# Norm 1 in the transposed layout of host-laid inputs, with its means spread over the partitions by TensorE, and a fill with an order of its own over all PSUM banks

### What does this kernel compute?

```python
h = max(layernorm(x), 0)
agg = (adj @ h) / max(sum(adj, -1), 1e-6)
x = x + relu(concat([h, agg], 2) @ W.T)
h = max(layernorm(x), 0)
q, k, v = (h @ Wq.T + bq, h @ Wk.T + bk, h @ Wv.T + bv)      # 8 heads of 32
attn = softmax(q @ k.T * 32**-0.5 * (adj + adj), -1)
x = x + (attn @ v) @ Wo.T + bo
```

### What does the change do?

The host lays a second copy of x with features on the partitions (`xt`, 256 KB a batch). Norm 1 subtracts the node's mean from `xt` and applies the ReLU there; the factor 1/std, which is positive, is taken out of the ReLU and put into the self part (a scale on ACT) and into the rows of the transposed adjacency matrix (POOL). The means come from the statistics of x and are spread over the partitions by two transpositions of a broadcast column; in the first four batches a product with a constant matrix makes them instead. The four transpositions and the two halves of the normalisation on DVE go. The fill is written out in an order of its own on every engine, with its own order of loads, and some of its results go to the banks of scores, transposed attention and context. In the steady order `neighbour_input_lo` moves from step 3 to step 4, and the loads of one iteration are xt, adjt, x.

The diff, cut to its core (code that was only moved into a function is left out):

```diff
-WARM_FIRST, WARM_PRODUCT, WARM_SECOND = 11, 5, 6
+WARM_FIRST, WARM_MEANS, WARM_NEIGHBOURS, WARM_QUERIES = 10, 6, 5, 4
...
-            for c in range(-AHEAD, 2 * FIRST_PAIR):
+            for c in range(2 * FIRST_PAIR):
                 iteration((0, c))
...
+        def front_bank(kind, m):
+            early_banks = {("nbr", 0): ps_s[0], ("nbr", 1): ps_s[1],
+                           ("q", 0): ps_s[0], ("q", 1): ps_ctx,
+                           ("y2t", 0): ps_t[0], ("y2t", 1): ps_t[0],
+                           ("mean", 1): ps_t[0], ("mean", 3): ps_t[1]}
+            usual = {"self": 0, "v": 0, "out": 0, "nbr_in": 1, "nbr": 1, "q": 1, "k": 2, "y2t": 2, "mean": 2}
+            if isinstance(m[0], int) and (kind, m[1]) in early_banks:
+                return early_banks[kind, m[1]]
+            return ps_front[usual[kind]]
...
 # SP
+            def load_xt(m):
+                wait_count(sp, s_h1t_lo, m, 1, -1)
+                pass_waits(sp, s_passed)
+                sp.dma_start(xt_sb[m[1] % 2][:, :, :], batch_of(xt, m)).then_inc(s_xt[m[1] % 2], 16)
...
+            def fill():
+                load_xt(number(0))
+                load_weights(s_w_nbr, (w_raw[:, W0 + T:WQ, :], w0[:, T:, :]))
+                load_x(number(0))
+                load_adjt(number(0))
+                load_weights(s_w_self, (w_raw[:, W0:W0 + T, :], w0[:, :T, :]))
+                load_xt(number(1))
+                load_adjq(number(0))
...
+                load_xt(number(2))
+                copy_mask(number(0))
+                load_adjt(number(2))
+                load_xt(number(3))
+                copy_mask(number(1))
+                load_adjq(number(2))
...
+                stacks(number(0))
...
 # PE
+            def first_means(m):
+                wait_dma(pe, s_xt, m)
...
+                for c in range(T):
+                    last = mm(front_bank("mean", m)[:, 0, :], mean_of_rows[:, :], xt_sb[m[1] % 2][:, c, :],
+                              start=(c == 0), stop=(c == T - 1))
+                last.then_inc(s_row_mean, 1)
+            def means(m):
+                wait_count(pe, s_mv1, m, 1, 1)
+                wait_count(pe, s_h2t_lo, shifted(m, -2), 1, 1)
+                for t in range(T):
+                    last = nc.tensor.transpose(front_bank("mean", m)[:, 0, t * P:t * P + P],
+                                               mv1[:, t, 0:1].to_broadcast([P, P]), ident[:, :])
+                last.then_inc(s_row_mean, 1)
+            def fill():
+                pe.wait_ge(s_ident, 2)
+                warm(WARM_FIRST)
+                first_means(number(0))
+                warm(WARM_MEANS)
+                first_means(number(1))
+                neighbour_input(number(0))
+                self_product(number(0))
+                warm(WARM_NEIGHBOURS)
+                neighbours(number(0))
+                neighbour_input(number(1))
+                self_product(number(1))
+                first_means(number(2))
+                neighbours(number(1))
+                second_norm_transposed(number(0))
+                output_bias()
+                warm(WARM_QUERIES)
+                queries(number(0))
+                keys(number(0))
+                neighbour_input(number(2))
+                self_product(number(2))
+                first_means(number(3))
+                values(number(0))
+                neighbours(number(2))
+                second_norm_transposed(number(1))
+                scores(number(0), 0)
...
                     if g == 6 and there(i, 4):
-                        wait_count(pe, s_y1, m, 1, 1)
-                        transposed(ps_front[2], y1).then_inc(s_y1t, 1)
+                        means(shifted(i, 4))
...
 # ACT
+            def self_copy(m):
...
+                for t in range(T):
+                    last = nc.scalar.activation(self_part[:, t, :], front_bank("self", m)[:, t, :], ACT.Identity,
+                                                scale=rstd1[:, t:t + 1])
+            def first_norm_hi(m):
+                wait_count(act, s_centred, m, 1, 1)
...
+                nc.scalar.activation(h1t[0][:, :, :], xt_sb[m[1] % 2][:, :, :], ACT.Relu)\
...
 # DVE
+            def centre(m):
+                wait_count(dve, s_row_mean, m, 1, 1)
+                wait_dma(dve, s_xt, m)
+                v.tensor_tensor(xt_sb[m[1] % 2][:, :, :], xt_sb[m[1] % 2][:, :, :],
+                                front_bank("mean", m)[:, 0, :].unsqueeze(1).to_broadcast([P, T, N]), ALU.subtract)\
+                 .then_inc(s_centred, 1)
...
+                    if g == 4 and there(i, 3):
+                        neighbour_input_lo(shifted(i, 3))
...
-                        normalised(y1, x_sb[m[1] % 2], mv1, rstd1).then_inc(s_y1, 1)
...
+                    if g == 6 and there(i, 4):
+                        centre(shifted(i, 4))
...
 # POOL
+            def adjacency_scaled(m):
...
+                for t in range(T):
+                    last = gp.tensor_scalar(adjt_sb[m[1] % 2][:, t, :], adjt_sb[m[1] % 2][:, t, :],
+                                            rstd1[:, t:t + 1], 0.0, ALU.mult, ALU.add)
...
+                    if g == 5 and there(i, 4):
+                        adjacency_scaled(shifted(i, 4))
...
 # host
+        "xt": np.ascontiguousarray(x.reshape(B, P, T, T, P).transpose(0, 4, 3, 2, 1)).reshape(B, P, T, N),
```

More of the change, by code:

```diff
@@ L257, in iteration @@
                 if there(i, 4):
[L258 to L271, removed]
-                if there(i, 1):
[L273 to L281, removed]
-                if there(i, 2):
[L283 to L289, removed]
+                    load_xt(shifted(i, 4))
+                    load_adjt(shifted(i, 4))
+                    load_x(shifted(i, 4))
+                if there(i, 1):
+                    stacks(shifted(i, 1))
+                if there(i, 2):
+                    copy_mask(shifted(i, 2))
+            fill()
             run(sp, iteration)
@@ L365, in output_bias, with weights_there, keys @@
                   .then_inc(s_bias_ready, 1)
-            pe.wait_ge(s_ident, 2)
-            warm(WARM_FIRST)
+            def weights_there(split):
+                pe.wait_ge(s_w_hi, min(split, 5))
+                pe.wait_ge(s_w_lo, split)
+            def keys(m):
+                wait_count(pe, s_h2t_lo, m, 1, 1)
+                if at_start(m, 0):
+                    weights_there(4)
+                    wait_count(pe, s_centred, number(2), 1, 1)
+                elif at_start(m, 1):
+                    wait_count(pe, s_k_lo, number(0), 1, 1)
+                elif there(m, 2):
+                    wait_count(pe, s_centred, shifted(m, 2), 1, 1)
+                product(front_bank("k", m), W, h2t, first_s=WK).then_inc(s_k, 1)
@@ new lines, in queries, with self_product @@
+            def queries(m):
+                wait_count(pe, s_h2t_lo, m, 1, 1)
+                if at_start(m, 0):
+                    weights_there(3)
+                    wait_count(pe, s_l0_sum, number(0), 1, 1)
+                elif at_start(m, 1):
+                    pe.wait_ge(s_bias_copied, 1)
+                else:
+                    bank_read(pe, (s_l0_sum, shifted(m, 1)), (s_q_lo, shifted(m, -1)))
+                product(front_bank("q", m), W, h2t, first_s=WQ).then_inc(s_q, 1)
+            def self_product(m):
+                if at_start(m, 0):
+                    weights_there(2)
+                wait_count(pe, s_h1t_lo, m, 1, 1)
+                if isinstance(m[0], int) and m[1] in (1, 2):
+                    wait_count(pe, s_self_copied, shifted(m, -1), 1, 1)
+                else:
+                    bank_read(pe, (s_added, shifted(m, -5)), (s_v_copied, shifted(m, -3)))
+                product(front_bank("self", m), h1t, W, first_m=W0).then_inc(s_self, 1)
@@ new lines, in neighbour_input @@
+            def neighbour_input(m):
+                if at_start(m, 0):
+                    weights_there(1)
+                wait_count(pe, s_h1t_lo, m, 1, 1)
+                if isinstance(m[0], int) and m[1] in (1, 2):
+                    wait_count(pe, s_nbr_in_lo, shifted(m, -1), 1, 1)
+                elif at_start(m, 3):
+                    wait_count(pe, s_l0_sum, number(2), 1, 1)
+                elif there(m, -2):
+                    wait_count(pe, s_q_lo, shifted(m, -2), 1, 1)
+                product(front_bank("nbr_in", m), h1t, W, first_m=W0 + T).then_inc(s_nbr_in, 1)
@@ new lines, in neighbours, with values @@
+            def neighbours(m):
+                wait_count(pe, s_nbr_in_lo, m, 1, 1)
+                wait_count(pe, s_at_hi, m, 1, 1)
+                wait_count(pe, s_at_lo, m, 1, 1)
+                product(front_bank("nbr", m), at, nbr_in).then_inc(s_nbr, 1)
+            def values(m):
+                if at_start(m, 0):
+                    weights_there(5)
+                wait_count(pe, s_h2t_lo, m, 1, 1)
+                bank_read(pe, (s_self_copied, shifted(m, 2)),
+                              (s_added, shifted(m, -3)),
```

(181 more changed lines are left out.)

414 lines of the change are left out of this document (188 added, 226 removed).

### Where does the old version spend its time?

How to read it: one execution, slowest core, us unless ns; L and a number is a source line. 1 busy time by engine, 2 the same in 40 slices (tenths; PEclk the granted TensorE clock), 3 DMA queues, 4 the chain that set the end, 5 groups by cost and what they waited for, 6 DMA issues and landing times.

```text
span 630.4 us, 21351 instructions
## 1 busy us (share of the span) xinstructions
PE 605.4 (96%) x5554; PEld 563.7 (89%) x5554; DVE 536.5 (85%) x2149; ACT 534.0 (85%) x1606; POOL 457.6 (73%) x1000
## 2 busy tenths in 40 slices
PE   7688999999999999999999999999999999999986
PEld 6587899999999999999999999999999999998764
DVE  4778899898998888899888899998889899897762
ACT  3237999888989898898989888998988898988994
POOL 3336887877777787777778777777787877776672
PEclk8989999999999999999999999999999999999989
DMA  5146566666665565666555665655566665544550
GB/s 200 68 98 179 143 175 154 174 153 154 177 155 148 152 167 150 166 167 157 151 150 158 157 175 150 165 150 151 152 169 161 152 166 155 152 120 124 135 118 35
DMA packets 50997, 94.30 MB, mean 150 GB/s; under 512 B 9233, under 2 KB 9234, under 8 KB 50962
## 3 DMA queue, kind: packets, MB, share of 16 engines
q1 hardware_dynamic: 50962, 93.89, 57.2%
HBM read 26.74 MB, written 8.39 MB: 56 GB/s over the span
## 4 chain that ended last, share of the span: by engine, by line
PE 87%; DVE 4%; ACT 4%; issue 2%; SPq 1%; DMA 1%; POOL 1%; POOLq 0%; DVEq 0%; ACTq 0%
PE ps_front L304 48%; PE ps_t L313 17%; PE ps_s L331 9%; PE ps_ctx L353 9%; PE ps_front L313 4%; ACT probs L491 2%; SPq L238 1%; DVE y L611 1%; DVE stats L595 0%; DMA adjq_sb<-adjq 0%; POOL probs L804 0%; DMA mask<-adjq_sb 0%; DVE ctxt_lo L743 0%; DVE masked L624 0%; DVE nbr_in_lo L717 0%
## 5 line engine op out<-in xcount | busy, mean ns | idle before, releaser
L804 POOL TENSOR_SCALAR probs<-probs,inv_sum 128x256 f32<-128x256 f32 x512 | 243.3, 488 | 34.6 <-DVE inv_sum L634 34.3
L491 ACT ACTIVATE probs<-masked,neg_max 128x256 f32<-128x256 f32 x512 | 258.1, 516 | 4.6 <-POOL neg_max L795 4.2
L624 DVE CUSTOM_DVE_ANT_0 masked<-ps_s,mask 128x256 f32<-128x256 f32 x512 | 194.5, 418 | 34.9 <-PE ps_s L331 31.2
L313 PE MATMUL ps_t<-ident,probs 128*128 128x128 f32 x1024 | 134.9, 274 | 1.9 <-ACT attn_t_last L506 1.0
L313 PEld LDWEIGHTS ps_t<-ident,probs 128*128 128x128 f32 x1024 | 116.3, 141 | 3.3 <-POOL probs L804 2.4
L331 PE MATMUL ps_s<-kq_stack 96*128 96x256 f32 x512 | 114.8, 306 | 2.6 <-DMA kq_stack<-kq 1.9
L795 POOL TENSOR_SCALAR neg_max<-row_max 128x2 f32<-128x2 f32 x256 | 56.1, 223 | 74.5 <-DVE row_max L624 42.1
L491 ACT ACTIVATION_READ_ACCUMULATOR probs<-masked,neg_max 128x1 f32 x512 | 105.6, 206 | 0.0
L506 ACT ACTIVATE attn_t_first<-ps_t 128x512 f32<-128x512 f32 x128 | 75.8, 592 | 33.6 <-PE ps_t L313 33.6
L331 PEld LDWEIGHTS ps_s<-kq_stack 96*128 96x128 f32 x512 | 78.4, 191 | 4.6 <-DVE row_max L624 3.3
L506 ACT ACTIVATE attn_t_last<-ps_t 128x512 f32<-128x512 f32 x128 | 78.3, 613 | 0.5 <-PE ps_t L313 0.5
(11 more groups left out here) (78 smaller groups left out, 1564.1 us busy)
## 6 DMA issues: line engine op xcount, KB each, us to landing
kq_stack<-kq SPq DMA_DIRECT2D x384, 128.0 KB, 2.4
x_sb<-x SPq DMA_DIRECT2D x32, 256.0 KB, 2.7
adjt_sb<-adjt SPq DMA_DIRECT2D x32, 256.0 KB, 2.8
adjq_sb<-adjq SPq DMA_DIRECT2D x32, 256.0 KB, 2.7
mask<-adjq_sb SPq DMA_DIRECT2D x32, 256.0 KB, 2.3
out<-out_sb SPq DMA_DIRECT2D x32, 256.0 KB, 2.7
w_raw<-w SPq DMA_DIRECT2D x2, 256.0 KB, 3.5
w_raw<-wq SPq DMA_DIRECT2D x1, 256.0 KB, 4.8
```

The costliest lines, as they stand in the source:

```text
L313: last = nc.tensor.transpose(dst[:, f, t * P:t * P + P], src[:, t, f * P:f * P + P], ident[:, :])
L491: last = nc.scalar.activation(probs[p][:, t, :], masked[p][:, t, :], ACT.Exp, bias=neg_max[:, p, t:t + 1], scale=SCALE2, accum_out=row_sum ...
L624: last = v.tensor_tensor_reduce(out=masked[p][:, t, :], in0=ps_s[g % 2][:, t, :], in1=mask[m][:, t, :], scale=1.0, scalar=LOWEST, op0=ALU. ...
L804: last = gp.tensor_scalar(probs[p][:, t, :], probs[p][:, t, :], inv_sum[:, p, t:t + 1], 0.0, ALU.mult, ALU.add)
```

### How long did it take before?

| what | value |
|---|---|
| median of 3 runs | 631.06 us (629.89 to 631.44) |
| profiled execution, own time | 632.49 us |
| its span | 630.4 us |
| PE busy | 605.4 us (96%) |
| PE weight loads busy | 563.7 us (89%) |
| VectorE (DVE) busy | 536.5 us (85%) |
| ScalarE (ACT) busy | 534.0 us (85%) |
| GpSimd (POOL) busy | 457.6 us (73%) |
| DMA | 94.30 MB, mean 150 GB/s |

### Faster or slower?

Change in run time: +1.1%.

The changed kernel takes 637.44 us (median of 4 runs, 636.59 to 641.65) beside 631.25 us for the kernel before (4 runs). The ratio is 1.0111, 95% interval 1.0061 to 1.0162: it is slower by 1.1%. The profiled execution took 638.09 us and its span is 636.3 us, 5.9 us longer than before.

The account below looks back on a forecast made before the run. TensorE (PE) alone was taken to set the steady part's time, while in the fill it waits on other engines and loads. 631 - 5 (steady part) - 12 (fill) = 614 us, 8 times in 10 between 605 and 624.

Parts of the forecast that it names:

- Nobody overtakes PE, but the slack of DVE and ACT shrinks, so I count 5 us: Steady part: TensorE (PE) stays the limit despite work added on VectorE (DVE), ScalarE (ACT) and GpSimd; gain 5 us, not 6.
- The gain of the steady part itself: Steady part, norm 1: two fewer transpositions at 0.11 us each in some 28 batches give 6 us, counted as 5 us.
- The fill's term: First 64 us: 27 us lost by TensorE; the new order and earlier loads win under half of it, 12 us.
- The way to a slower kernel that was named: Loop: norm 1's late VectorE and ScalarE steps make TensorE wait 0.7 us in 28 iterations, 20 us lost, 634 us; slower 0.06.

### Why was the prediction wrong?

The main cause of the slower time is the order of GpSimd's work in the loop. GpSimd (POOL) works through its list in order. The new norm 1 adds a scaling of the adjacency matrix there, 0.94 us a batch, ahead of its split (1.9 us), and the row maxima of head 7 stand behind both; ScalarE cannot start that head's exponential without them and stood 1.4 us for them in each batch (35.5 us between 96 and 560 us). Some 0.3 us of the 1.4 are the maxima's own pass, 0.52 us long where it was 0.19, beside a VectorE pass of the new norm 1. In addition norm 2's factor 1/std was moved ahead of the maxima of head 2, and GpSimd stood 2.1 us a batch there for VectorE's statistics. ScalarE, 90% busy, had no room for the wait. By the waits of the profile its later results reached VectorE late (0.5 us a batch at the queries), and TensorE stood 0.74 us a batch for a remainder that VectorE makes, at the end of that chain. A batch took 18.68 instead of 18.27 us, 10.5 us over 26 batches. Putting the factor back alone brought 18.46 us a batch (629.95 us in all); putting the maxima of head 7 ahead of the split as well brought 18.08 us and 621.78 us, with every instruction of the new norm 1 still there and TensorE busy for all of the 464 us again. With the factor put back and the scaling left out of the loop instead, the batch took 18.08 us too (621.36 us in all). The factor's move together with that of the neighbour input's remainder, made in the kernel before, left its batch at 18.27 us: they cost time in the loop only together with the new norm 1.

Point by point:

- The step that failed is the sentence "Nobody overtakes PE, but the slack of DVE and ACT shrinks, so I count 5 us". It took 1 us off the gain of 6 us for everything that the change adds on the other engines, judging GpSimd by its busy share (78% before, two passes more) and ScalarE by the same. Instead of that 1 us the loop lost 16 us over 26 batches, 0.63 us in each. A share says how much work fits; it does not say what stands behind a pass in the queue. The trace of before held the warning: the maxima of head 7 began 0.23 us ahead of the exponential that needs them and take 0.19 us, and GpSimd worked without a gap of over 0.1 us from the place of the new pass up to them, so that 0.94 us ahead of them could not be free. The move of norm 2's factor was not weighed at all.
- The gain of the steady part itself was right in mechanism and size: two transpositions fewer at 0.11 us each, put at 5 us after the deduction. With GpSimd's order mended, TensorE is busy without a gap again and a batch is 0.19 us under before, 5 us over 26 batches.
- The fill's term was over twice too large. The start of the kernel was to win 12 us, just under half of the time that TensorE lost there; the first output came 5.4 us earlier (76.42 against 81.83 us). The first scores did come 10 us earlier (35.4 against 45.3 us), but half of that was given back before the first output: from 48 to 64 us TensorE issued 87 instructions at a granted clock of 0.79, where it had issued 109 at 1.00. Before, the clock had been lowered earlier, to 0.89 in two of the four stretches of 16 us; over the first 64 us it is 0.95 in both kernels. In the two kernels with the batch at 18.08 us the first output came 4.9 us (maxima ahead of the split) and 3.9 us (scaling left out) earlier than before, so what is left of the fill's gain does not hang on the loop's fault. What gave the rest back was read from the traces only and not isolated.
- The way to a slower kernel that was named had nearly the right loss and the wrong road; a slower kernel had a chance of 0.06. It let norm 1's new steps on VectorE and ScalarE hold up TensorE for 0.7 us a batch; the loss against the batch without the fault was 0.6 us, but it came over GpSimd. That its 634 us lie near the measured 637.44 is partly luck: it lost 20 us and won 17, where the loop's fault cost 16 us and fill and transpositions together won some 10. Putting the remainder that TensorE waited for one step earlier on VectorE removed that wait and gained nothing (18.74 us a batch).

The Trainium skill (Perfetto Trace Analysis, section Optimization Strategies) advises, where the matmul engine waits for others, to optimize the engines that block the critical path. This case agrees as far as the place goes: GpSimd was busy for 80% of the loop and blocked it, and 18.68 became 18.08 us by two changes of its order, without any of its work taken away.

### What carries over to other kernels?

Before work is added to an engine with idle time, look in its order for what stands behind the new pass, and for how early that result is ready today against the moment its reader starts; this margin, not the busy share, is the room. A wait shown at the bottleneck can be the end of a chain: moving the thing waited for removed the wait and none of the time, and the source was found by following the chain back to the engine that was busy with something nobody needed yet while another waited for its next result. A result that others wait for, however small (0.2 us in the kernel before), belongs ahead of a long pass that nobody needs yet.

### What did the runs show of the hardware that was not expected?

The granted clock fell from 48 to 60 us of the changed kernel, though not after every stretch in which TensorE had little to do. Some of its stretches of 4 us in the fill:

```profile
36.00:40.00 4.00, 1.54 (x11) 1.34 (x12) 3.84 (x15) 1.05 (x3) 2.38 (x5) 1.00 0.93 207
40.00:44.00 4.00, 4.00 (x37) 4.00 (x36) 2.78 (x15) 3.69 (x13) 1.01 (x3) 1.00 0.71 225
...
48.00:52.00 4.00, 1.44 (x10) 1.11 (x10) 3.81 (x19) 2.94 (x10) 3.12 (x8) 0.93 0.92 203
52.00:56.00 4.00, 3.82 (x18) 3.82 (x19) 2.44 (x11) 2.05 (x7) 4.00 (x10) 0.50 0.82 179
56.00:60.00 4.00, 4.00 (x27) 4.00 (x26) 2.84 (x12) 3.58 (x12) 2.82 (x6) 0.71 0.17 66
```

After the stretch from 48 us, in which TensorE was busy for 1.44 us, the next one ran at 0.50, which is the lower of its two levels (1.2 GHz), and brought 18 instructions, where 4 us in the loop of the kernel before bring 38 (4364 in 464 us). That thin stretch was in effect paid twice, once idle and once at half the clock. After the stretch from 36 us, with 1.54 us, the clock stayed at 1.00 and the next one brought 37. What made the difference is not shown here.

GpSimd's small pass lasted longer beside a VectorE pass with both operands in SBUF. From 96 to 560 us of the changed kernel the maxima of head 7 met VectorE's remainder of norm 1 (h1t_lo, from xt_sb and h1t_hi) in all of 24 batches, took 0.51 to 0.53 us instead of 0.19, and ended 0.05 us after it each time. That VectorE pass in turn began beside the second pass of GpSimd's split (at_lo, from adjt_sb and at_hi in SBUF) and ended 0.55 us after it each time, however early it had begun: it took 0.68 to 0.80 us, and 1.01 to 1.05 us with the maxima ahead of the split, where it began earlier against it. In the kernel before, where the remainder read one operand from PSUM, all of its 26 passes took 0.68 us. No run isolated this; it is what the passes that meet in time have in common.
